# Four-layer vision tower, three gated feed-forward stages: order of weight casts, routing turn, buffers and dummy matmuls

**Profiler page.** One profiled execution on the slowest core, in us unless ns is written; L12 is line 12 of the kernel. 1 busy time (PEld: TensorE's weight loads), 2 busy tenths in 40 slices (PEclk: granted clock), 3 DMA queues, 4 the chain that ended last, 5 costly groups with the idle time before them and its releaser, 6 DMA issues.

```text
span 646.2 us, 15673 instructions; the slowest of 8 cores (635.5 to 646.2 us)
## 1 busy us (share of the span) xinstructions
PE 598.6 (93%) x5277; PEld 553.3 (86%) x5277; DVE 413.3 (64%) x1007; ACT 311.1 (48%) x744; POOL 91.0 (14%) x122
## 2 busy tenths in 40 slices
PE   8799998989999999899997999999989899979997
PEld 7799788989999888799996764799988888869997
DVE  1677666986885577678876364489976268961101
ACT  2823226633644345457654235377653566624331
POOL 0122210013352000000000100000100065640100
PEclk9999899999999999999897999999996989999999
DMA  8713342198323046536531231028941100110950
GB/s 239 252 67 132 133 140 122 13 309 302 149 75 112 2 131 197 182 145 252 208 149 65 77 120 66 1 69 271 392 168 67 57 10 2 65 40 28 329 227 9
DMA packets 14283, 86.83 MB, mean 134 GB/s; under 512 B 1596, under 2 KB 2302, under 8 KB 6014
## 3 DMA queue, kind: packets, MB, share of 16 engines
q1 hardware_dynamic: 14206, 85.83, 38.0%
HBM read 85.62 MB, written 0.20 MB: 133 GB/s over the span
## 4 chain that ended last, share of the span: by engine, by line
PE 74%; DVE 9%; issue 8%; ACT 7%; DVEq 0%; ACTq 0%; POOL 0%; POOLq 0%
PE ps L272 34%; PE ps L749 4%; PE ps L1138 4%; PE ps L189 3%; PE ps L410 3%; PE ps L1823 2%; DVE hb L1970 2%; PE ps L449 1%; PE ps L1490 1%; PE ps L1312 1%; PE ps L1288 1%; PE ps L1278 1%; PE ps L388 1%; PE ps L1545 1%; PE ps L279 1%
## 5 line engine op out<-in xcount | busy, mean ns | idle before, releaser
L189 PE MATMUL ps<-mean_sb 128*128 128x128 f32 x346 | 47.4, 285 | 4.1 <-DVE HT L1415 1.6
L189 PEld LDWEIGHTS ps<-mean_sb 128*128 128x128 f32 x346 | 43.7, 199 | 7.1 <-issue 7.0
L1970 DVE TENSOR_TENSOR_SCAN hb<-dA,h,ps 128x256 f32<-128x256 f32 x64 | 42.4, 723 | 7.4 <-PE ps L1833 5.0
L1161 ACT ACTIVATE f0raw<-ps 128x516 f32<-128x516 f32 x36 | 21.9, 609 | 42.5 <-PE ps L272 40.5
L1241 POOL TENSOR_TENSOR HT<-HT,f0scaled 128x516 f32<-128x516 f32 x8 | 27.0, 3373 | 95.7 <-DVE f0scaled L1195 95.5
L1166 ACT ACTIVATE f3hid<-ps,vecs 128x130 f32<-128x130 f32 x64 | 20.2, 366 | 33.2 <-PE ps L749 33.2
L1823 PE MATMUL ps<-dg,dt 128*128 128x256 f32 x128 | 34.1, 389 | 0.9 <-DVE hb L1970 0.9
L1193 DVE SCALAR_TENSOR_TENSOR f3scaled<-ps,vecs,f3rows 128x130 f32<-128x130 f32 x16 | 4.9, 347 | 43.9 <-PE ps L1138 36.1
L1903 ACT ACTIVATE dA<-d,a3c 128x256 f32<-128x256 f32 x64 | 28.3, 500 | 8.1 <-DVE hb L1970 7.5
L749 PE MATMUL ps<-XN,ring 128*128 128x130 f32 x256 | 30.0, 275 | 0.7 <-DVE XN L240 0.7
L225 ACT ACTIVATE SQ<-XC 128x258 f32<-128x258 f32 (+1 forms) x17 | 7.1, 420 | 47.7 <-DVE XC L248 47.6
(11 more groups left out here) (749 smaller groups left out, 2097.9 us busy)
## 6 DMA issues: line engine op xcount, KB each, us to landing
ring<-in_w_f_up SPq DMA_DIRECT2D x33, 1024.0 KB, 5.9
ring<-in_w_f_dn SPq DMA_DIRECT2D x25, 1024.0 KB, 8.0
ring<-in_w_a SPq DMA_DIRECT2D x8, 706.0 KB, 16.9
ring<-in_w_a SPq DMA_DIRECT2D x8, 577.5 KB, 4.2
f2rowsb<-f_rows SPq DMA_DIRECT2D x1, 2193.0 KB, 17.6
f2rowsa<-f_rows SPq DMA_DIRECT2D x1, 1548.0 KB, 11.6
f1rowsb<-f_rows SPq DMA_DIRECT2D x1, 1032.0 KB, 10.5
ring<-in_w_a SPq DMA_DIRECT2D x1, 1024.0 KB, 4.9
```

What stands on the lines that cost most here:

```text
L189: pe.matmul(ps[:, bank, 0:P], x, x, start=True, stop=True)
L1161: act.activation(self.raw[G % 3], self.bank_pair(G), ACT.Silu).then_inc(self.sem("sig"), 1)
L1970: ins = dve.tensor_tensor_scan(hb3[q % HB][:, i, :], dA3[q % DA][:, i, :], state_in(q)[:, i, :], h03[:, ct, n:n + 1], ALU.mult, ALU.add)
```

**Old kernel.**

| | us |
|---|---|
| median of 3 runs | 646.86 |
| lowest of 3 runs | 646.69 |
| the profiled execution | 647.76 |
| its span on the slowest core (core 1) | 646.2 |
| busy: TensorE (PE) | 598.6 (93%) |
| busy: VectorE (DVE) | 413.3 (64%) |
| busy: ScalarE (ACT) | 311.1 (48%) |

**Reference program.**

```python
def _L0_ffn_ref(x, w1_shared, w2_shared, w1_routed, w2_routed, w_router):      # 8 experts + 1 shared, I = 1024
    cw = normalised_top2(softmax(x @ w_router))                                # one weight per token and expert
    out = silu(x @ w1_shared) @ w2_shared
    for e in range(8):
        out = out + cw[:, e:e + 1] * (silu(x @ w1_routed[e]) @ w2_routed[e])
    return out

def _L1_ffn_ref(x, Wg, W1, b1, W2, b2, W3, b3):                                # 16 experts, I = 256
    for e in range(16):
        h = silu(x @ W1[e].T + b1[e]) * (x @ W3[e].T + b3[e])
        y = y + (h @ W2[e].T + b2[e]) * weight(e)                              # grouped top-4 of sigmoid scores
    return y

def _L2_ffn_ref(x, classifier_weight, bias, gate_up_proj, down_proj):          # 32 experts, I = 128
    for e in range(32):
        gate, up = split(x @ gate_up_proj[e].T)
        out = out + weight(e) * ((silu(gate) * up) @ down_proj[e].T)           # top-6 of a softmax over 40
    return out

h = layernorm(patchify(x) @ W) with a class token
for attn, ffn in layers:                                                       # 4 layers
    h = h + attn(layernorm(h))
    h = h + ffn(layernorm(h))
```

**Modification.** In f0, the up weights of unit 1 and the down weights of unit 0 are cast inside the first attention (`A0_SPARE`, 12 pieces instead of 4, five of them at its seventh pair), no longer in unit 0. The routing turn moves from the middle of the first output products to behind the first hidden group of unit 1; eight routing steps come ahead of the first hidden split instead of two. In f1 the down weights are cast four steps ahead instead of two, with seven buffers instead of five. In f1 and f2 ScalarE casts the down weight before it rounds the hidden product, TensorE runs two dummy matmuls before each output in the tail, and fewer routing steps come ahead of the first step (5 for 7, 6 for 9).

```diff
--- before.py
+++ after.py
@@ -61,7 +61,7 @@
         return [x[1:] for x in sorted(up + dn, key=lambda x: x[0])]
 
 
-FFNS = [Ffn("f0", 9, 8, False, 8, 9, 2, T, 1, 0, 0, 1, 1, 9), Ffn("f1", 16, 2, True, 16, 16, 4, T, 3, 7, 2, 2, 4, 10),
+FFNS = [Ffn("f0", 9, 8, False, 8, 9, 2, T, 1, 0, 0, 1, 1, 9), Ffn("f1", 16, 2, True, 16, 16, 4, T, 3, 7, 4, 2, 4, 10),
         Ffn("f2", 32, 1, True, 40, 33, 6, T, 5, 13, 7, 4, 8, 10), Ffn("f3", 8, 8, False, 8, 8, 1, OWN, 1, 0, 0, 1, 1, 8)]
 
 
@@ -358,6 +358,9 @@
 
         def R(e):
             return EMAX - e
+
+        A0_SPARE = [[], [], [], [("up", 0, 0)], [("up", 0, 1), ("up", 0, 2)], [("up", 0, 3), ("dn", 0, 0)],
+                    [("dn", 0, 1), ("dn", 0, 2), ("dn", 0, 3), ("up", 1, 0), ("up", 1, 1)], [("up", 1, 2), ("up", 1, 3)]]
 
         def a0_pe(pe):
             n0.pe(pe)
@@ -522,8 +525,8 @@
                 act.activation(g0[n % 2], ps[:, 2, 0:N], ACT.Silu, bias=w[:, 1283:1284]).then_inc(sem("a0_vg"), 1)
                 if n + 2 < HP:
                     split(n + 2)
-                if n >= 4:
-                    f0.high_up(act, 0, n - 4)
+                for kind, u, g in A0_SPARE[n]:
+                    (f0.high_up if kind == "up" else f0.high_dn)(act, u, g)
             ready_table(act, ACT.Ln)
 
         def a0_dve(dve):
@@ -616,8 +619,8 @@
                     split(n + 2)
                 if n + 1 < HP:
                     mask(n + 1)
-                if n >= 4:
-                    f0.low_up(dve, 0, n - 4)
+                for kind, u, g in A0_SPARE[n]:
+                    (f0.low_up if kind == "up" else f0.low_dn)(dve, u, g)
                 add(n)
                 if n + 2 < HP:
                     prep(n + 2)
@@ -934,6 +937,8 @@
                 al = Arena(weights_at)
                 self.wu = [[al.take(f"{p}wu{s}{x}", f.up_w, dtype=fr) for x in ("hi", "lo")] for s in range(self.slots)]
                 self.wd = [[al.take(f"{p}wd{s}{x}", f.dn_w, dtype=fr) for x in ("hi", "lo")] for s in range({"f1": 5, "f2": 11}[p])]
+                if p == "f1":
+                    self.wd += [[ar.take(f"{p}wd{s}{x}", f.dn_w, dtype=fr) for x in ("hi", "lo")] for s in (5, 6)]
                 cut = f.rows // 2
                 early = al.take(f"{p}rowsa", cut, w)
                 assert al.at <= floor
@@ -969,6 +974,9 @@
                         if (s, g) == self.turn_at:
                             self.turn(pe)
                         if g == 0 and 0 <= o < f.units:
+                            if s > f.units:
+                                self.wait(pe, "raw", f.units * f.groups)
+                                keep_clock(pe, 2, bank=0)
                             self.output(pe, o)
                 keep_clock(pe, 4, bank=0)
 
@@ -1008,18 +1016,18 @@
                             self.high_up(act, s + f.ahead, g)
                         if g:
                             continue
+                        if 0 <= v < f.units:
+                            self.high_dn(act, v, 0)
                         if 0 <= r < f.units:
                             self.wait(act, "raws", r + 1)
                             self.wait(act, "out", r - 2)
                             act.copy(self.hid[r % 3][0], self.prod[r % len(self.prod)]).then_inc(self.sem("hi"), 1)
-                        if 0 <= v < f.units:
-                            self.high_dn(act, v, 0)
 
             def dve(self, dve):
                 f, w = self.f, self.f.width
                 self.tokens_dve(dve)
                 route = self.route_dve(dve)
-                for _ in range({"f1": 7, "f2": 9}[self.p]):
+                for _ in range({"f1": 5, "f2": 6}[self.p]):
                     next(route)
                 for s in self.steps_range():
                     v, r, l = s - f.lag + f.lead, s - f.lag, s - f.lag - 1
@@ -1111,6 +1119,8 @@
                         self.hidden(pe, u, g).then_inc(self.sem("hps"), 1)
                         if G == 0 and not f.split:
                             self.logits_pe(pe)
+                        if G == f.groups and f.split:
+                            self.turn(pe)
 
                 def outputs(u):
                     bank = self.out_bank(u)
@@ -1120,7 +1130,7 @@
                     if not f.split:
                         loaded(pe, "f3_dn", u)
                     for d in range(C):
-                        if u == 0 and d == 1:
+                        if u == 0 and d == 1 and not f.split:
                             self.turn(pe)
                         for m in range(f.mt):
                             col, first, last = m * D + d * P, m == 0, m == f.mt - 1
@@ -1166,9 +1176,9 @@
                                 ins = act.activation(self.hid[u % 2][0][:, m, :], self.bank(G, i), ACT.Relu,
                                                      bias=vec("f3_b1")[:, u * f.mt + m:u * f.mt + m + 1])
                             ins.then_inc(self.sem("sig"), 1)
-                        if f.split and u + 1 < f.units:
+                        if f.split and 0 < u and u + 1 < f.units:
                             self.high_up(act, u + 1, g)
-                        if f.split:
+                        if f.split and u:
                             self.high_dn(act, u, g)
                 if f.split:
                     ready_table(act, ACT.Ln)
@@ -1179,8 +1189,8 @@
                 self.tokens_dve(dve)
                 route = self.route_dve(dve)
                 if f.split:
-                    next(route)
-                    next(route)
+                    for _ in range(8):
+                        next(route)
 
                 def scale(u):
 
@@ -1200,7 +1210,7 @@
                         dve.tensor_tensor(self.h[:, :, 0:w], self.h[:, :, 0:w], o, ALU.add).then_inc(self.sem("added"), 1)
 
                 for u in range(f.units):
-                    if u == 2:
+                    if u == (1 if f.split else 2):
                         for _ in route:
                             pass
                         self.turned(dve)
@@ -1216,12 +1226,13 @@
                         if G == 0 and not f.split:
                             next(route)
                             next(route)
-                        if f.split and u + 1 < f.units:
+                        if f.split and 0 < u and u + 1 < f.units:
                             self.low_up(dve, u + 1, g)
                         if u < 2:
                             next(route, None)
+                        if f.split and u:
+                            self.low_dn(dve, u, g)
                         if f.split:
-                            self.low_dn(dve, u, g)
                             self.wait(dve, "hi", G + 1)
                             dve.tensor_tensor(lo, r, hi.bitcast(f32), ALU.subtract).then_inc(self.sem("hid"), 1)
                         if u < 2:
```

**After the run.** New time over old: 0.9929, so faster.

| | before | changed |
|---|---|---|
| median of the runs, us | 647.06 | 642.75 |
| lowest, us | 646.69 | 640.96 |
| profiled execution, us | 647.76 | 640.96 |
| its span on the slowest core (core 1 in both), us | 646.2 | 639.4 |

The ratio is 0.9929, with a 95% interval of 0.9908 to 0.9950: 0.5 to 0.9% faster. It leaves out one slow run of each kernel (663.7 and 654.2 us), which the medians include. The forecast was 638.0 us.

What follows compares the result with a forecast made beforehand. The prediction took TensorE to bound the kernel (93% busy). Its terms, 4.0 - 1.8 + 4.0 + 1.0 + 1.5 = 8.7 us off 646.9, gave 638.0 us, range 632.0 to 644.0.

Steps and rivals of the forecast that it cites:

- The tails' loop: f1's tail: casting weights ahead and first on ScalarE cuts a step from 2.69 to about 2.0 us; six steps give 4 us.
- The dummies fill waits: f1's tail: two dummy matmuls cost about 0.45 us but mostly fill TensorE's waits there.
- The prediction's way to a slower kernel: Casts crowd VectorE in the attention (4 us), 22 dummy pairs sit on the path (10 us): near 651 us.
- The low clock bounds f2's tail: f2's tail: six matmuls take 1.63 us at half speed, 1.27 at full speed with two dummies; 1 us net gain.
- f0 gives back 4.0 us: f0: with unit 0 free of casts, nearly all of TensorE's removable waits (2.1, 1.1 and 0.8 us) come back.
- Attention 1 pays 1.8 us: First attention: five VectorE casts precede the seventh pair's residual add, delaying the eighth pair's mix; estimated cost 1.8 us.
- Shorter routing gives 1.5 us: Fewer routing steps ahead of the first steps save 0.5 us in f1 and 1 us in f2.

**Why the prediction held its range, and where its steps missed.**

The main cause of the outcome is the order of two instructions on ScalarE, less what the dummies cost. With the weight cast ahead of the rounding of the hidden product, and without the dummies, the kernel took 635.8 us (ratio 0.984); with the cast put back behind the rounding, it took 647.2 us (1.001). Between these two f1 takes 3.9 us and f2 5.7 us more, of which 3.2 and 3.7 us stand at equal clock; the rest goes with low stretches of the clock. The dummies then give back 0.9% of the 1.6% (0.984 to 0.993), which leaves the measured 0.7%.

The forecast of 638.0 us, range 632 to 644, held the measured 642.75 us, but half of the 8.7 us came. What is missing in the sum is f0 (2.5 us less than the 4.0 us forecast) and the shorter routing (1.5 us forecast, none seen). The terms for f1's and f2's tails came out near their numbers by luck: the mended loop gave more than forecast in both, and the dummies took about as much away again.

- **The tails' loop: right in kind, mis-sized.** The prediction had VectorE and ScalarE in a loop from one scaling to the next, 2.69 us a step, which the earlier cast would cut to about 2.0 us in f1. In each step with a weight cast VectorE's weight subtraction waited 0.78 us for that cast on ScalarE, which stood behind a rounding that waited for VectorE's own scaling of that step. "ScalarE/VectorE/GpSimdE queues are strict FIFO", says the Trainium skill, PSUM — Partial Sum Buffer, Engine vs sequencer instructions; by that rule a cast that needs nothing waits behind a rounding that does, and the trace agrees with 0.78 us a step. After the change a step with a cast takes 1.82 us and one without 1.2 to 1.3, and the lead of four leaves three casts among the tail's seven scalings instead of five: they span 9.2 us instead of 15.0. At equal clock f1 went from 88.4 to 82.6 us without dummies. Of this the order has 3.2 us (85.8 with the old order and the new lead), the lead with its buffers and the shorter routing 2.6 us. In f2, where the lead is unchanged, the order has 3.7 us (87.6 to 87.9, against 83.6 to 84.2). For f1's tail the prediction had 4.0 us; the mended tail gave 5.8, the dummies took 2.0 of it, and 3.8 was left (88.4 to 84.6).
- **The dummies fill waits: wrong, the costliest step.** It held that 0.45 us a pair would mostly fill waits in f1. The loop that made those waits is what the same change removes, so the pairs lie on TensorE's path. Taking them out saves 2.0 us in f1, of 3.6 us for its eight pairs, and 3.5 us in f2, of 6.3 us for its fourteen, and 6 us or so of the time. The prediction's way to a slower kernel, with all 22 pairs on the path for 10 us, came true by about half. Even in the kernel before they were not free: added there alone, f1 took 89.3 us on cores without a low stretch, against 88.5.
- **The low clock bounds f2's tail: wrong for the steps of the loop.** Six matmuls at half speed took 1.63 us, and the prediction took a step of that length to be the clock's. The loop of VectorE and ScalarE takes as long: with the dummies alone added to the kernel before, no core is at the low level in f2, and the two engines still turn at 1.72 us a step; f2 takes 90.4 us, 2.0 more than before. While the loop ran, TensorE at half speed just kept its pace, so that the clock did not matter there. In f1 before, a core with 6.8 us at the low level in the tail took 88.4 us, one with none 88.5. The Trainium skill, TensorE: Matmul & The Clock Gate, Terms, puts the penalty at the low time times the lost share of pulses; by it 6.8 us at half rate would be 3.4 us, an estimate, and the measured 0 decides here. Behind f2's loop the low clock did cost. There TensorE makes seven outputs in a row, in the kernel before on the slowest core, which had 13.7 us at the low level in f2 (start, us, what):

```profile
492.42 7.44 PE ps L272 x42
```

  With ScalarE's old order put back and no dummies, the seven outputs took 5.3 us on the cores without a low stretch in f2 (87.6 to 87.9 us for f2) and 7.1 to 7.4 us on those with 10.2 to 13.7 us of it (89.5 to 89.9). Where TensorE is the limit throughout, as in f0, one low stretch of 3.4 us costs about 1.5 us (117.4 and 118.9 us). The 1.0 us net that was forecast for f2's tail came (88.4 to 87.4), but as 4.5 us from the loop and the clock behind it, less 3.5 us for the dummies.
- **f0 gives back 4.0 us: mis-sized, 1.5 us came.** The waits of 2.1 us (for the first scaled product) and 1.1 us (for the first activation) stayed. The first was put down to casts, splits and routing that crowd VectorE and ScalarE, but it is set by the place of that scaling, behind two groups of unit 3 in VectorE's order. With the scaling one group earlier f0 falls from 116.0 to 113.8 us and the wait is gone. Only the 0.8 us for a weight's low part and smaller gaps went with the change in f0.
- **Attention 1 pays 1.8 us: right.** On cores without a low stretch it takes 80.6 to 81.3 us with the twelve casts and 78.7 to 79.7 with four, about 1.7 us more. The cause is the named one: the eighth pair's mix waits 1.7 us for the add behind the five casts, and with the add ahead of them the stage falls to 79.6. So the whole f0 part is worth nothing that can be told from the noise: about 1.5 us gained, as much paid, and with that part undone the kernel took 641.0 us (ratio 0.9894 to 0.9939, against 0.9908 to 0.9950 with it).
- **Shorter routing gives 1.5 us: not seen.** In f2 the wait for the first product fell from 1.4 to 0.2 us, but the turn now waits 1.0 us for the routing weights, where none was listed before (TensorE's waits of the changed kernel, 410 to 496 us):

```profile
PE ps L720 <- DVE route_cw L918: 1.0, 1, 1.0
...
PE ps L272 <- DVE f2prod L1056: 0.2, 1, 0.2
```

  In f1 it is the same: a wait of 0.7 us for the first product is gone, and one of 0.7 us for the routing weights is new. With ScalarE's old order put back and the shorter routing kept, f2 took 87.6 us at the least, and before the change 87.7. The share of this in f1 was not timed apart.

What stays open: where low stretches of the clock fall outside the tails. Attention 4, which the change doesn't touch, took 77.1 us instead of 75.6 in the changed kernel's profile, with a low stretch on six of eight cores, and two of eight before; but with the same code for attention 4 in all kernels the count of cores ran from none to all eight. In the other direction, f0 had a low stretch on five of eight cores before and on one with the dummies alone added, where f0 is the same code. Such differences of 1.5 us a stage are therefore not put down to the change.

**What to carry to other kernels.**

In a loop between two in-order engines, put the instruction that waits for nothing ahead of the one that waits for the other engine: here that alone was worth 3 to 4 us in each of two tails. Judge dummy matmuls after the loop is mended: here they then cost 5.5 us in the two stages, as TensorE no longer waited for most of their time. A low clock cost nothing here while the loop set the pace, and about 2 us in the outputs behind it, so look first at which of the two a low stretch covers. A wait whose releaser is an in-order engine need not be that engine's load: ask first where in its order the releasing instruction stands.

**What was unexpected of the hardware.**

With two dummies a step (0.45 us) the clock stays at its upper level all through both tails, but without them, once the loop was mended, it mostly stays there too: 0.9 us a core on average at the low level in f1 and 1.7 in f2, against 7.7 and 9.0 before. One low stretch of 3.4 us cost 1.5 us in f0, a TensorE-bound stage, and 6.8 us at the low level cost nothing in f1's old tail.
